# A split first load, the key bias on VectorE, and idle products inside the first norm

## The diff under test

The first tile of x gets a transfer of its own, issued by ScalarE; SyncE's first transfer brings the second tile and the columns of constants. VectorE starts the statistics of each tile when its own transfer has landed. The diagonal matrix and its product are gone: VectorE computes `gate_two` = tanh + 1, and then (key + bias) * `gate_two` from the key's bank. The 12 idle products ahead of the first norm become 11, then 3 once the first tile and the identity are there, 3 after the statistics, 1 after the reciprocal of the deviation, and 1 behind each transpose.

```diff
--- before.py
+++ after.py
@@ -101,9 +101,9 @@
         sb = lambda name, shape, dt=F32: c.enter_context(nc.sbuf_tensor("sb_" + name, shape, dt))
         psum = c.enter_context(nc.psum_tensor("bank", [P, 8, 512], F32))
         bank = [psum[:, i, :] for i in range(8)]
-        names = """in_x in_gqk in_vp consts in_rows in_router in_exp0 in_front in_lanes in_norms
+        names = """in_x0 in_x in_gqk in_vp consts in_rows in_router in_exp0 in_front in_lanes in_norms
             in_gu0 in_gu1 in_gu2 in_gu3 in_down idle_high set stats0 std0 rstd0 xn
-            half_bias diag_k xnT_p xnT k_p gate_p q_p th kg kr q_exp qr k_exp feats ones w_vp_p w_vp b_v vp_p vp attn_p attn_dve attn_act
+            half_bias xnT_p xnT k_p gate_p q_p th gate_two kg kr q_exp qr k_exp feats ones w_vp_p w_vp b_v vp_p vp attn_p attn_dve attn_act
             ctx_p den xb r1 stats1 std1 rstd1 x1 x1T_p x1T x1T_dve logits0_p logits0 y_p chain0 shifted0 exp0 picked0 coef0
             z_dve z_two z_one z_one_pool z_act r2_p r2 stats2 std2 std3 rstd2 rstd3 xc x2 x2T_p x2T x2T_dve q2_p k2_p selections squares lanes_high keys_high
             lanes_low norms_p norms_high norms slots_p vg_p values gates slots_act slots_dve d_p u u_act dist logd
@@ -162,8 +162,8 @@
         with ExitStack() as phase:
             early = lambda name, shape: phase.enter_context(nc.sbuf_tensor("sb_" + name, shape, F32))
             xn, xnT = early("xn", [P, TILES, D]), early("xnT", [P, SEQ])
-            half_bias, diag_k = early("half_bias", [P, 1]), early("diag_k", [P, P])
-            th, kg, kr, qr = (early(n, [P, SEQ]) for n in "th kg kr qr".split())
+            half_bias = early("half_bias", [P, 1])
+            th, gate_two, kg, kr, qr = (early(n, [P, SEQ]) for n in "th gate_two kg kr qr".split())
             q_exp, k_exp, q_feat, k_feat = (early(n, [P, SEQ]) for n in "q_exp k_exp q_feat k_feat".split())
             w_gqk = early("w_gqk", [P, 3 * D])
             w_vp, w_vp_raw, b_v = early("w_vp", [P, D]), early("w_vp_raw", [P, 2 * D]), early("b_v", [P, P])
@@ -184,6 +184,7 @@
 
         ROUTE, DOWN = 5, 2
 
+        BUSY_FRONT = [11, 3, 3, 1, 1, 1]
         BUSY = [12, 6, 2, 4, 2, 14, 8, 2, 16, 12, 16, 5, 9, 2, 2]
         silu, h = ([sb(f"{n}{i}", [P, SEQ]) for i in range(RING)] for n in ("silu", "h"))
         gathered = sb("gathered", [REST, E // GATHER, SEQ])
@@ -285,7 +286,7 @@
             def load(to, name, sem):
                 sp.dma_start(to, dram[name]).then_inc(s[sem], 16)
 
-            load(first[:], "first", "in_x")
+            sp.dma_start(first[:, D:], dram["first"][:, D:]).then_inc(s["in_x"], 16)
             load(w_gqk[:], "w_gqk", "in_gqk")
             load(w_vp_raw[:], "w_vp", "in_vp")
             load(rows[:], "rows", "in_rows")
@@ -389,10 +390,8 @@
                 act.wait_ge(s[s_stats], TILES + 1)
                 nc.scalar.activation(ln[n][2][:], ln[n][1][:, :, 1], ACT.Sqrt, bias=col(EPS)).then_inc(s[s_std], 1)
 
+            act.dma_start(first[:, 0:D], dram["first"][:, 0:D]).then_inc(s["in_x0"], 16)
             act.preload_act_table_set("sqrt_and_others")
-            act.wait_ge(s["consts"], 2)
-            act.wait_ge(s["in_x"], 16)
-            nc.scalar.activation(diag_k[:], ident, ACT.Copy, scale=col(B_K)).then_inc(s["diag_k"], 1)
             deviations(0, "stats0", "std0")
             act.preload_act_table_set("exp_and_others")
             act.wait_ge(s["half_bias"], 1)
@@ -538,8 +537,8 @@
             nc.vector.tensor_copy(norms[2 * NORMS:2 * NORMS + 1, :].rearrange("p (t n) -> p t n", t=TILES),
                                   unit[2 * NORMS:2 * NORMS + 1, :].unsqueeze(1).to_broadcast([1, TILES, P])
                                   ).then_inc(s["idle_high"], 1)
-            dve.wait_ge(s["in_x"], 16)
-            for t in range(TILES):
+            for t in range(TILES):
+                dve.wait_ge(s["in_x" if t else "in_x0"], 16)
                 statistics(0, x[:, t, :], t, s["stats0"])
             moments_of(dve, 0, s["stats0"])
             dve.wait_ge(s["std0"], 1)
@@ -553,9 +552,11 @@
                                         ).then_inc(s["xnT"], 1)
             nc.vector.tensor_scalar(half_bias[:], col(B_GATE), 0.5, None, ALU.mult).then_inc(s["half_bias"], 1)
             nc.vector.tensor_copy(b_v[:], col(B_V).to_broadcast([P, P])).then_inc(s["b_v"], 1)
+            dve.wait_ge(s["th"], 1)
+            nc.vector.tensor_scalar(gate_two[:], th[:], 1.0, None, ALU.add).then_inc(s["gate_two"], 1)
+            dve.wait_ge(s["gate_two"], 1)
             dve.wait_ge(s["k_p"], 1)
-            dve.wait_ge(s["th"], 1)
-            nc.vector.scalar_tensor_tensor(kg[:], th[:], 1.0, k_bank[:, 0:SEQ], ALU.add, ALU.mult).then_inc(s["kg"], 1)
+            nc.vector.scalar_tensor_tensor(kg[:], k_bank[:, 0:SEQ], col(B_K), gate_two[:], ALU.add, ALU.mult).then_inc(s["kg"], 1)
             dve.wait_ge(s["kg"], 1)
             nc.vector.tensor_scalar(kr[:], kg[:], 0.5, 0.0, ALU.mult, ALU.max).then_inc(s["kr"], 1)
             dve.wait_ge(s["w_vp_p"], 1)
@@ -805,22 +806,25 @@
 
 
             pe.wait_ge(s["idle_high"], 1)
-            keep_busy(BUSY[0], 6)
-            pe.wait_ge(s["in_x"], 16)
+            keep_busy(BUSY_FRONT[0], 6)
+            pe.wait_ge(s["in_x0"], 16)
             pe.wait_ge(s["consts"], 2)
-            pe.wait_ge(s["diag_k"], 1)
-            mm(k_bank[:, 0:SEQ].rearrange("p (t n) -> p t n", t=TILES), diag_k[:], unit[:].unsqueeze(1).to_broadcast([P, TILES, P]),
-               start=True, stop=False)
+            keep_busy(BUSY_FRONT[1], 6)
+            pe.wait_ge(s["stats0"], TILES + 1)
+            keep_busy(BUSY_FRONT[2], 6)
+            pe.wait_ge(s["rstd0"], 1)
+            keep_busy(BUSY_FRONT[3], 6)
             for t in range(TILES):
                 pe.wait_ge(s["xn"], t + 1)
                 turn(turned[t], xn, t).then_inc(s["xnT_p"], 1)
+                keep_busy(BUSY_FRONT[4 + t], 6)
             pe.wait_ge(s["in_gqk"], 16)
             for t in range(TILES):
                 pe.wait_ge(s["xnT"], t + 1)
                 last = mm(gate_bank[:, t * P:(t + 1) * P], w_gqk[:, 0:D], xnT[:, t * P:(t + 1) * P], start=True, stop=True)
             last.then_inc(s["gate_p"], 1)
             mm(q_bank[:, 0:SEQ], w_gqk[:, D:2 * D], xnT[:], start=True, stop=True).then_inc(s["q_p"], 1)
-            mm(k_bank[:, 0:SEQ], w_gqk[:, 2 * D:3 * D], xnT[:], start=False, stop=True).then_inc(s["k_p"], 1)
+            mm(k_bank[:, 0:SEQ], w_gqk[:, 2 * D:3 * D], xnT[:], start=True, stop=True).then_inc(s["k_p"], 1)
             pe.wait_ge(s["in_vp"], 16)
             mm(w_vp_bank[:, 0:D], w_vp_raw[:, 0:D], w_vp_raw[:, D:2 * D], start=True, stop=True).then_inc(s["w_vp_p"], 1)
             pe.wait_ge(s["b_v"], 1)
```

## What the kernel has to compute

```python
def _layernorm(x, axis=-1, eps=1e-05): ...
# layer 0, attention
mu, var = mean(x), mean(square(x - mu))
xn = (x - mu) * rsqrt(var + 1e-5) * ln_g + ln_b
q, k, v = split(xn @ w_qkv + b_qkv, 3)
gate = sigmoid(xn @ w_gate + b_gate)
k = k * gate
q, k = elu(q) + 1.0, elu(k) + 1.0
attn = (q @ k.T) * causal
out = (attn @ v) / (sum(q * cumsum(k)) + 1e-6) @ w_proj + b_proj
x = layernorm(x + out)
# then: top-2 of 8 experts (linear), layernorm; 16-head attention with
# weights (1e-4 + distance)^-2, layernorm; top-2 of 8 gated silu experts, layernorm
```

## Baseline

| | us |
|---|---|
| time, median of 3 (93.09 to 93.2) | 93.13 |
| the profiled execution's own time | 92.86 |
| span of its slowest core (core 5) | 91.0 |
| spans of the 8 cores | 88.9 to 91.0 |

### One profiled run, no edit

One profiled execution on the slowest core, in us unless ns is written; L12 is line 12 of the kernel. 1 busy time (PEld: TensorE's weight loads), 2 busy tenths in 40 slices (PEclk: granted clock), 3 DMA queues, 4 the chain that ended last, 5 costly groups with the idle time before them and its releaser, 6 DMA issues.

```text
span 91.0 us, 1651 instructions; the slowest of 8 cores (88.9 to 91.0 us)
## 1 busy us (share of the span) xinstructions
PE 79.6 (87%) x592; PEld 62.5 (69%) x592; DVE 60.7 (67%) x179; ACT 53.5 (59%) x88; POOL 42.6 (47%) x53
## 2 busy tenths in 40 slices
PE   5989999999899858996899876899999999999910
PEld 3558687659466536674665335489999999999900
DVE  2461577698667899996894654559774646476671
ACT  5535294868373899999999961473333333333620
POOL 7400302251059989999918960008599990000000
PEclk9999999999999985569999999999999999999999
DMA  1779999999600000000000000000000000000002
GB/s 27 163 210 267 229 393 378 328 328 338 270 0 4 0 0 7 0 0 0 0 0 0 0 0 7 0 0 4 0 0 7 0 0 0 4 0 0 0 0 58
DMA packets 2246, 6.88 MB, mean 76 GB/s; under 512 B 381, under 2 KB 1021, under 8 KB 2110
## 3 DMA queue, kind: packets, MB, share of 16 engines
q1 hardware_dynamic: 2094, 6.71, 23.9%
q10 hardware_dynamic: 144, 0.07, 0.3%
HBM read 6.65 MB, written 0.13 MB: 74 GB/s over the span
## 4 chain that ended last, share of the span: by engine, by line
PE 61%; ACT 26%; DVE 8%; issue 2%; DVEq 0%
PE bank L1069 11%; ACT sb_w L469 7%; ACT sb_w L486 7%; PE bank L801 6%; PE bank L1031 6%; PE bank L1033 6%; PE bank L1032 5%; ACT sb_w L491 5%; PE bank L872 4%; PE bank L804 3%; PE bank L890 2%; ACT L494 1%; PE bank L971 1%; PE bank L938 1%; DVE sb_stats L527 1%
## 5 line engine op out<-in xcount | busy, mean ns | idle before, releaser
L801 PE MATMUL bank<-sb_idle_high 128*128 128x256 bf16 x132 | 19.9, 304 | 2.7 <-ACT sb_w L486 1.2
L801 PEld LDWEIGHTS bank<-sb_idle_high 128*128 128x128 bf16 x132 | 14.1, 110 | 6.9 <-ACT sb_w L486 1.8
L516 ACT ACTIVATE sb_silu<-bank 128x256 f32<-128x256 f32 x22 | 8.5, 386 | 16.4 <-PE bank L1033 16.3
L370 POOL TENSOR_TENSOR sb_gu_low<-sb_gu_raw,sb_gu_high 128x512 fp32r<-128x512 f32 x11 | 14.0, 1277 | 0.8
L1031 PE MATMUL bank<-sb_x_high,sb_gu_high 128*128 128x256 f32 x42 | 13.5, 320 | 0.0
L1069 PE MATMUL bank<-sb_down_raw,sb_h 128*128 128x128 f32 (+1 forms) x88 | 13.2, 274 | 0.0
L775 DVE TENSOR_TENSOR sb_h<-bank,sb_silu 128x256 f32<-128x256 f32 (+2 forms) x23 | 9.3, 407 | 4.8 <-ACT sb_silu L516 4.7
L1033 PE MATMUL bank<-sb_x_high,sb_gu_low 128*128 128x256 f32 x42 | 11.8, 282 | 0.0
L1032 PE MATMUL bank<-sb_x_low,sb_gu_high 128*128 128x256 f32 x42 | 11.8, 281 | 0.0
L1069 PEld LDWEIGHTS bank<-sb_down_raw,sb_h 128*128 128x128 f32 (+1 forms) x88 | 11.7, 191 | 0.0
L1031 PEld LDWEIGHTS bank<-sb_x_high,sb_gu_high 128*128 128x128 f32 x42 | 8.0, 190 | 0.0
(11 more groups left out here) (211 smaller groups left out, 153.3 us busy)
## 6 DMA issues: line engine op xcount, KB each, us to landing
sb_gu_raw<-w_gu SPq DMA_DIRECT2D x3, 768.0 KB, 11.2
sb_down_raw<-w_down SPq DMA_DIRECT2D x1, 1536.0 KB, 17.5
sb_w_exp<-w_exp SPq DMA_DIRECT2D x1, 512.0 KB, 7.0
sb_gu_raw<-w_gu SPq DMA_DIRECT2D x1, 512.0 KB, 14.0
sb_front<-front SPq DMA_DIRECT2D x1, 384.0 KB, 8.8
sb_rows<-rows SPq DMA_DIRECT2D x1, 264.0 KB, 5.1
sb_sel_norms_raw<-sel_norms SPq DMA_DIRECT2D x1, 260.0 KB
sb_sel_lanes_raw<-sel_lanes SPq DMA_DIRECT2D x1, 256.0 KB, 8.2
```

The source lines that it names most:

```text
L370: pool.tensor_tensor(gu_low[:, lanes], gu_raw[:, lanes], gu_high[:, lanes].bitcast(F32), ALU.subtract).then_inc(s["w_low"], 1)
L516: nc.scalar.activation(silu[u % RING][:], gu_banks[u % 4][:, 0:SEQ], ACT.Silu).then_inc(s["silu"], 1)
L801: mm(bank[at][:, 0:SEQ], idle_high[:, 0:P], idle_high[:], start=True, stop=True)
```

## On the chip

Run time went down by 1.6%.

The kernel after the change takes 91.61 us (median of 4 runs, 91.50 to 91.79), against 93.16 us before, measured beside it. The ratio is 0.9835 with a 95% interval of 0.9818 to 0.9853. The profiled execution took 91.63 us with a slowest core of 89.8 us, against 92.86 us and 91.0 us before.

A forecast was written before the change was run, and what follows sets the result against it. The slowest core bounds the time, its lag made early where TensorE's matmuls bound the chain of waits. 93.13 - 2.1 + 0.4 gives 91.4 us, 91.5 with cores a little behind core 0; range 90.9 to 93.0 us.

The forecast's parts named there:

- The slowest core's lag is made at the start, by a low clock.: Start to first attention product: core 5's TensorE still at 1.2 GHz, core 0's at 2.4 GHz; lag 2.14 us.
- On both cores TensorE stood waiting in the first norm, and the change fills those waits.: First norm, cores 5 and 0: TensorE waits after earlier idle products; new idle products fill the waits; no separate size.
- The idle products bring every core to the upper level by the projections, which takes 2.1 us off the slowest core.: Projections: every core reaches the upper clock level, as core 0 does; about 2.1 us off the slowest core.
- The idle products delay the first transpose by about 0.3 us.: Ahead of first transpose: delay nearer 0.3 than 0.56 us; the two products around the transposes add about 0.1 us.
- The transfer of x lands a little sooner at most.: Load of x: lands at most a little sooner, feeding only waits the products now cover; counted as small.
- VectorE's extra addition for the key bias fits before the key projection ends, and so costs nothing.: Key bias on VectorE: the extra addition fits before the key projection ends; counted among the small rest.
- Leaving out ScalarE's diagonal and its product is small.: Start of kernel: the key bias leaves ScalarE and TensorE; counted among the small rest, without a size.
- The sum: Whole kernel: 93.13 - 2.1 + 0.4, or 91.4 us; cores a little behind core 0 make it 91.5 us.
- The strongest counter-case: Start: gaps between short groups keep one core's clock low; lag stays, delay paid, 93.5 us; slower by over 0.2%: 0.12.

## Review

### Why the prediction was right

The main cause of the measured gain: in the kernel before, on some cores TensorE was still at 1.2 GHz when it reached the projections, and was about 2 us late from there to the end. The added idle products fill most of its waits up to the projections, and with them no core was late. On core 5 the query projection went from 0.85 to 0.43 us, the start of the first attention product from 11.25 to 9.33 us, and the span from 91.0 to 89.2 us. A span of 90.7 us or more is called late here.

Three runs show it. The kernel before with nothing changed but idle products (14 and not 12 in front, and one behind each transpose) took 91.63 us with none of 56 core spans late, so the split load and the bias on VectorE are not needed for the gain. The same number of idle products in another order, with 11 in front, so that TensorE pauses for the product with the diagonal (0.25 to 0.39 us on four of the eight cores profiled), took 93.32 us with 7 of 64 late. The whole change with its 18 leading products in two lots and a pause of about 0.7 us between them took 93.50 us, against 91.61 us without the pause. The order with 11 in front ran on one chip, where the kernel before took 93.29 us, and the other two on a second chip, where it took 93.07 us; the gap between the two orders is far larger than that between the chips.

The steps of the prediction, one by one:

- *The slowest core's lag is made at the start, by a low clock.* Right. But the prediction read it as one core that stands out, and that was the draw of one execution. In 30 more executions of the kernel before, 86 of 240 core spans were late, on every core, between none and six at a time. The three executions with none took 91.43 to 91.63 us.
- *On both cores TensorE stood waiting in the first norm, and the change fills those waits.* The place was misread for core 5. Its trace marks no pause from the first idle product to the end of the transposes. The pause it had, of 0.34 us, lay behind them, ahead of the gate projection. After the change that pause is 0.23 to 0.26 us on six cores, which are at the upper level by then, and none is marked on cores 4 and 6, which are not.
- *The idle products bring every core to the upper level by the projections, which takes 2.1 us off the slowest core.* Right for the query and key projections: all eight query projections took 0.43 us. Core 5 gained 1.8 us, as it also pays the costs. Cores 4 and 6 still ran part of their gate projection at the lower level (1.07 us on core 4 against 0.72 on core 5), and at 89.8 us they set the time.
- *The idle products delay the first transpose by about 0.3 us.* About right. On core 4 it started at 5.14 us against 4.82 us before, behind 18 idle products of 4.02 us. On core 0 it was 0.19 us later, and there the norm was waited for and not the products. Over the eight cores the delay was 0 to 0.35 us.
- *The transfer of x lands a little sooner at most.* This step missed: it landed no sooner. The first statistics started at 3.26 us in the mean of the eight cores, against 3.07 us before. On core 0 (3.12 against 2.92 us) this is the whole delay of its transposes. That the split itself costs this much is not shown, since with the one load put back they started at 3.17 us, in the mean and on core 0 alike. The section "Issuing engines are not separate DMA queues" of the Trainium skill's page "DMA: Bandwidth & Descriptors" says that transfers issued from different engines run on the same 16 DMA engines and interleave; the trace agrees so far as the second issuing engine brought nothing forward. With the one load put back the time of the kernel was 91.84 us (91.53 to 92.02), the same within its scatter.
- *VectorE's extra addition for the key bias fits before the key projection ends, and so costs nothing.* This step missed by a little. On core 0 the addition ended 0.03 us after the key projection. The join of key and gate then started 0.11 us after that projection's end, not 0.04, and took 0.06 us longer (0.48 for 0.42 us). This reaches the chain of waits: the first attention product took 0.39 to 0.41 us on the eight cores after the change, against 0.22 to 0.27 us before. With the bias put back on ScalarE and TensorE it took 0.26 or 0.27 us again. A term that was put at nothing costs about 0.14 us.
- *Leaving out ScalarE's diagonal and its product is small.* In the sum it was, but not for the cause. That product waits for x and for ScalarE, so with 11 idle products ahead it leaves a pause of up to 0.52 us, and the kernel keeps some late cores (93.24 us, 5 of 32 spans late, with the bias put back that way). Yet with the lot of 12 restored and the product gone, TensorE paused for 1.12 to 1.92 us ahead of the transposes, 25 of 32 core spans were late, and the time was 95.42 us. A product that nobody thinks of as filler had been part of the filling.

VectorE's rows on core 0, before:

```profile
2.92 0.49 DVE L527 BATCH_NORM_STATS2 sb_stats<-sb_first 128x6 f32<-128x128 f32 x2 [1.40 <-DMA sb_first<-first]
...
7.21 0.42 DVE L558 SCALAR_TENSOR_TENSOR sb_kg<-sb_th,bank 128x256 f32<-128x256 f32 x1 [1.25 <-PE bank L823]
```

and after:

```profile
3.12 0.49 DVE L526 BATCH_NORM_STATS2 sb_stats<-sb_first 128x6 f32<-128x128 f32 x2 [1.60 <-DMA sb_first<-first]
...
7.48 0.48 DVE L559 SCALAR_TENSOR_TENSOR sb_kg<-bank,sb_first,sb_gate_two 128x256 f32<-128x256 f32 x1
```

The first row of each is the start of the statistics, 0.20 us later after the change; the second is the join of key and gate, 0.27 us later.

The sum came out (91.5 forecast, 91.61 measured), and luck has a share in it. In the two profiled executions the slowest span fell by only 1.2 us, from 91.0 to 89.8, as cores 4 and 6 come up late; the medians fell by 1.55 us, and the one before depends on how many cores happen to be late. The sum also rests on one profile of the kernel before that had a late core. Three of 30 later executions had none, and from a profile of one of these no gain would have been read.

The strongest counter-case, that the short groups leave pauses and a core stays late, did not occur. The 18 idle products stand as one row on all eight cores, with no pause of 0.15 us or more among them, and the largest space between the last of them and the first transpose is 0.10 us. That the case names a real danger was shown by the late cores with pauses of 0.30 to 0.73 us.

What stays open is how short a pause a core tolerates, and which of the added products is needed. A pause alone does not tell a late core from another. In the kernel before, TensorE's rows on the late core 5:

```profile
3.67 1.19 PE L812 MATMUL bank<-sb_unit,sb_diag_k 128*128 128x256 f32 x2
4.80 0.73 PE L804 MATMUL bank<-sb_consts,sb_xn 128*128 128x128 f32 x2
5.88 1.19 PE L820 MATMUL bank<-sb_xnT,sb_w_gqk 128*128 128x128 f32 x4 [0.34 <-DVE sb_xnT L552]
```

and the gate projection on core 6, which was not late:

```profile
6.02 0.71 PE L820 MATMUL bank<-sb_xnT,sb_w_gqk 128*128 128x128 f32 x4 [0.42 <-DVE sb_xnT L552]
```

Core 6 had the longer pause and was at the upper level by its end. So "no pause up to the transposes" held on core 5 as well, and it was late. No run adds only the two products in front or only those behind the transposes. No run has the whole change with its 18 products in one lot either; that the splitting into groups does nothing is read from the traces alone.

### What to carry to other kernels

When a kernel's time is that of the slowest of eight cores, look at the durations of the same early matmuls on every core and over several executions: one profile shows one draw. Fill TensorE's waits from its first product to the first real chain, and put the filler ahead of whatever has to be waited for, not behind it; a real product that has a wait of its own can open a pause. Before a small product is taken off TensorE at the start, check that it was not what filled the wait.

### What the runs showed of the hardware

Which cores are late changes from execution to execution of one kernel: none to six of eight in the kernel before, with the same program, on each of two chips. The section "Part 1: The HAM clock gate" of the Trainium skill's page "TensorE: Matmul & The Clock Gate" says that the activity window behind the clock gate is free-running and does not reset when a kernel starts. By that rule such a lottery is to be expected, and the counts (86 of 240 core spans late, none to six at a time) agree.

At the start of the kernel the granted clock in the profile does not show the lower level. Here is a stretch around the query and key projections (us, busy time and instructions of each engine, granted clock, DMA share, GB/s), first of core 5, then of core 0, both of the kernel before:

```profile
6.90:8.90 2.00, 2.00 (x7) 1.64 (x7) 0.09 (x1) 1.32 (x3) 0.00 (x0) 1.00 1.07 276
```

```profile
6.10:8.00 1.90, 1.90 (x12) 1.47 (x12) 0.76 (x3) 1.55 (x4) 0.00 (x0) 1.00 1.09 334
```

Both say 1.00, yet core 0 gets through 12 records of matmuls where core 5 gets through 7. There only the duration of a known product (0.85 or 0.43 us for the query projection) tells the two levels apart. Later in the span the granted clock does show the level. This is its row on the page of the kernel before (core 5, 40 slices of 2.3 us, in tenths):

```profile
PEclk9999999999999985569999999999999999999999
```

The 5s, at about 34 to 39 us, are the lower level again. The slices up to nearly 10 us, where core 5's products take twice as long, read 9.
